# Output products of an attention kernel from split float32r operands, with the second half of a pair reordered

**Profiler page.** The page is one execution under the profiler, slowest core; times in us unless marked ns, Lnnn a source line. Parts: engine busy times, 40 slices in busy tenths (PEclk is TensorE's granted clock), DMA queues, the critical chain, the costliest instruction groups (busy, mean ns, idle before and its releaser), DMA issues.

```text
span 556.1 us, 21296 instructions
## 1 busy us (share of the span) xinstructions
PE 520.5 (94%) x8966; PEld 403.8 (73%) x8966; DVE 399.3 (72%) x1242; ACT 292.0 (52%) x844; POOL 175.0 (31%) x236
## 2 busy tenths in 40 slices
PE   4686998899999999999999999999999999999975
PEld 4474876678777777778787778777877777787844
DVE  6766767577676859595968687777767685859574
ACT  1436646538282736465554636373828273746452
POOL 6682001514242322324241515151424232332231
PEclk9599999999999999999999999999999999999989
DMA  8910008735261708080807152443425160700002
GB/s 285 356 64 1 1 2 345 292 139 207 91 255 41 305 13 334 3 340 5 336 10 284 63 227 118 182 166 142 203 99 246 59 287 19 327 4 11 4 2 77
DMA packets 19679, 82.65 MB, mean 149 GB/s; under 512 B 4736, under 2 KB 8960, under 8 KB 11008
## 3 DMA queue, kind: packets, MB, share of 16 engines
q1 hardware_dynamic: 19584, 81.29, 37.4%
HBM read 80.24 MB, written 1.05 MB: 146 GB/s over the span
## 4 chain that ended last, share of the span: by engine, by line
PE 83%; DVE 8%; issue 5%; ACT 2%; DMA 1%; POOL 0%; SPq 0%; DVEq 0%; ACTq 0%
PE bank L439 24%; PE bank L457 11%; PE bank L574 11%; PE bank L604 11%; PE bank L542 7%; PE bank L564 6%; PE bank L594 3%; DVE turned_o L1051 2%; PE bank L448 2%; PE bank L586 2%; PE bank L625 2%; PE bank L522 1%; PE bank L631 1%; PE bank L509 1%; DVE xr_xn L891 1%
## 5 line engine op out<-in xcount | busy, mean ns | idle before, releaser
L392 POOL TENSOR_TENSOR prob_pad<-prob_pad,rloc 128x384 f32<-128x384 f32 (+1 forms) x128 | 99.7, 800 | 300.5 <-DVE rloc L1040 299.3
L775 ACT ACTIVATE prob_pad<-s_neg,ncol 128x192 f32<-128x192 f32 (+1 forms) x256 | 112.1, 440 | 50.2 <-DVE ncol L1009 49.3
L1009 DVE CUSTOM_DVE_ANT_0 s_neg<-bank,mask_l 128x192 f32<-128x192 f32 (+1 forms) x256 | 74.3, 346 | 21.1 <-PE bank L542 19.5
L911 DVE TENSOR_TENSOR kvb<-bank,pos_T 64x512 f32<-64x512 f32 x124 | 85.2, 687 | 3.6 <-PE bank L439 0.8
L439 PE MATMUL bank<-xr_h,pw_h 128*128 128x512 f32 x192 | 80.8, 421 | 5.4 <-issue 3.8
L1046 DVE TENSOR_TENSOR acc<-acc,bank 128x512 f32<-128x512 f32 x64 | 44.0, 687 | 49.5 <-PE bank L604 49.5
L439 PE MATMUL bank<-xr_l,pw_h 128*128 128x512 f32 x192 | 75.9, 395 | 0.0
L439 PE MATMUL bank<-xr_h,pw_l 128*128 128x512 f32 x192 | 75.5, 393 | 0.0
L457 PE MATMUL bank<-conv_w,kvb 128*32 128x64 f32 x4096 | 71.8, 221 | 2.4 <-issue 2.3
L457 PEld LDWEIGHTS bank<-conv_w,kvb 128*32 128x32 f32 x4096 | 60.7, 110 | 16.6 <-issue 15.2
L791 ACT COPY turned_o<-bank 128x512 f32<-128x512 f32 (+1 forms) x112 | 57.6, 560 | 18.1 <-PE bank L574 12.7
(11 more groups left out here) (157 smaller groups left out, 823.2 us busy)
## 6 DMA issues: line engine op xcount, KB each, us to landing
conv_w<-in_conv_dram SPq DMA_DIRECT2D x64, 1024.0 KB, 9.7
proj_w<-in_proj_dram SPq DMA_DIRECT2D x16, 384.0 KB, 3.4
raw<-in_w_dram SPq DMA_DIRECT2D x2, 1024.0 KB, 10.9
out_w<-in_L_attn_w_out_dram SPq DMA_DIRECT2D x16, 128.0 KB, 2.1
acc<-in_L_attn_inp_dram SPq DMA_DIRECT2D x4, 256.0 KB, 3.6
pos_T<-in_pos_dram SPq DMA_DIRECT2D x1, 1024.0 KB, 7.8
out_dram<-acc SPq DMA_DIRECT2D x4, 256.0 KB, 2.2
conv_b<-in_bias_dram SPq DMA_DIRECT2D x16, 16.0 KB, 12.2
```

Of the source, the lines that this page charges most:

```text
L392: pool.tensor_tensor(out=prob[:, b % 4, :, lo:KW], in0=prob[:, b % 4, :, lo:KW], in1=rloc[:, b].unsqueeze(2).broadcast_to([P, 2, KW - lo]) ...
L775: act.activation(prob[:, b % 4, h, lo:KW], s_neg[:, b % 2, h, lo:KW], ACT.Exp, bias=ncol[:, b, h:h + 1], scale=-1.0, accum_out=lsum[:, b, ...
L911: dve.tensor_tensor(out=kvb[r, :, c:c + NB // 2], in0=ps[r, :].rearrange("p (n t) -> p t n", t=CBS), in1=pos, op=ALU.add).then_inc(bd2_rea ...
L1009: ins = dve.tensor_tensor_reduce(out=s_neg[:, b % 2, h, lo:KW], in0=p_sim[h][:, (b % 2) * 256 + lo:(b % 2) * 256 + KW], in1=mask_l[:, 1 if ...
```

**Old kernel.**

| what | before |
|---|---|
| median of 3 runs | 560.33 us (559.7 to 562.89) |
| profiled execution, own time | 557.84 us |
| span of its profile | 556.1 us |
| granted TensorE clock | 0.984 of full |
| TensorE matmul busy | 520.5 us (94%) |
| TensorE weight load busy | 403.8 us (73%) |
| VectorE busy | 399.3 us (72%) |
| ScalarE busy | 292.0 us (52%) |
| GpSimd busy | 175.0 us (31%) |
| output products (`y`), matmul busy | 62.1 us, 256 instructions |

**Reference program.**

```python
x = rms_norm(inp, rms_w)
q, k, v = split(x @ w_qkv)
ck = einsum('bhnti,hoit->bhno', k_blocks + k_pos, kc_w) + kc_b      # cv likewise
comp = softmax(mask(q @ ck.T * SCALE)) @ cv
local = local_attention(q, k, v)
out = (cw[..., 0:1] + cw[..., 1:2]) * local + cw[..., 2:3] * comp
out = out.transpose(0, 2, 1, 3).reshape(b, n, H * DH)
return out @ w_out
```

**Modification.** The output is no longer copied once in float32. ScalarE copies each half of `p_o` to `o_h` in float32r, and VectorE writes what is left, `p_o - o_h`, to `o_l`. GpSimd splits the rows of `w_out` in the same way into `ow_h` and `ow_l`. Each product becomes three float32r products: `o_h*ow_h + o_h*ow_l + o_l*ow_h`. The second half of a pass is put in another order: `comp_turn`, `turn_probs(2)` and `comp_out(0)` come earlier, `pv(3)` and the last quarter of the convolution stand between `y0` and `y1`, and the lists of the other engines follow. VectorE takes one of the two copies of turned probabilities in step 3 as well as in step 2, and GpSimd splits the projection's weights later.

```diff
--- before.py
+++ after.py
@@ -97,9 +97,12 @@
         with ExitStack() as early:
             w1_T = sb("w1_T", [P, KT, DFF], F32R, at=early)
             w2_T = sb("w2_T", [P, FT, DIM], F32R, at=early)
-        turned_o = sb("turned_o", [P, 2, 2, 4 * P])
-        prob_T = turned_o[:, 0].rearrange("p s (c b h n) -> p s c b h n", c=2, b=2, h=2)
-        o_T = turned_o[:, 1]
+        turned_pt = sb("turned_pt", [P, 2, 4 * P])
+        prob_T = turned_pt[:].rearrange("p s (c b h n) -> p s c b h n", c=2, b=2, h=2)
+        o_h = sb("o_h", [P, 2, 4 * P], F32R)
+        o_l = sb("o_l", [P, 2, 4 * P], F32R)
+        ow_h = sb("ow_h", [P, DIM], F32R)
+        ow_l = sb("ow_l", [P, DIM], F32R)
         ncol = sb("ncol", [P, T, 2])
         lsum = sb("lsum", [P, T, 2])
         rinv = sb("rinv", [P, T, 2])
@@ -114,7 +117,6 @@
         c_l = sb("c_l", [P, T * 2])
         c_r = sb("c_r", [P, T * 2])
         c_g = sb("c_g", [P, T * 2])
-        keeps_w2_T_clear = sb("keeps_w2_T_clear", [P, 128])
         pc_T = sb("pc_T", [P, S], F32R)
         conv_s = sb("conv_s", [P, DH])
         ck_bd = sb("ck_bd", [P, 2 * NB])
@@ -188,7 +190,7 @@
         sim_done, sim_read, exp_done = sem("sim_done"), sem("sim_read"), sem("exp_done")
         r_ready, p_ready, pt_done, pt_evac = sem("r_ready"), sem("p_ready"), sem("pt_done"), sem("pt_evac")
         pv_done, o_evac = sem("pv_done"), sem("o_evac")
-        comp_done = sem("comp_done")
+        comp_done, oh_ready, ow_split = sem("comp_done"), sem("oh_ready"), sem("ow_split")
 
         step_begun, split_begun = sem("step_begun"), sem("split_begun")
         stored = sem("stored")
@@ -394,16 +396,19 @@
 
                 scale(0)
                 scale(1)
+                pool.wait_ge(outw_in[s], (i + 1) * 16)
+                pool.wait_ge(filled[1], pr.p * (RING_PER_PAIR // 2) + RING0 // 2)
+                pool.tensor_copy(out=ow_h[:], in_=out_w[s][:]).then_inc(ow_split, 1)
+                pool.wait_ge(ow_split, pr.p * 2 + 1)
+                pool.tensor_tensor(out=ow_l[:], in0=out_w[s][:], in1=ow_h[:], op=ALU.subtract).then_inc(ow_split, 1)
                 scale(2)
                 scale(3)
-                if split:
-                    pool.wait_ge(filled[1], pr.ordinal("q1"))
-                    pool.wait_ge(pc_ready, pr.p + 1)
-                    split_high(s, i + 1, 0)
-                    split_high(s, i + 1, 1)
                 scale(4)
                 scale(5)
                 if split:
+                    pool.wait_ge(filled[1], pr.ordinal("q1"))
+                    split_high(s, i + 1, 0)
+                    split_high(s, i + 1, 1)
                     split_low(s, pr.p + 2, 0)
                     split_low(s, pr.p + 2, 1)
                 scale(6)
@@ -601,11 +606,12 @@
                     def f(ps):
                         for m in range(2):
                             c = (2 * (j % 2) + m) * P
-                            last = pe.matmul(ps[:, m * DIM:(m + 1) * DIM], o_T[:, half, c:c + P], out_w[s][:], start=True, stop=True)
+                            for n, (x, w) in enumerate(((o_h, ow_h), (o_h, ow_l), (o_l, ow_h))):
+                                last = pe.matmul(ps[:, m * DIM:(m + 1) * DIM], x[:, half, c:c + P], w[:], start=(n == 0), stop=(n == 2))
                         return last
 
                     pe.wait_ge(o_evac, p * 2 + (half + 1 + FREE_BANK))
-                    pe.wait_ge(outw_in[s], (i + 1) * 16)
+                    pe.wait_ge(ow_split, p * 2 + 2)
                     item(f"y{j}", f)
 
                 pe.wait_ge(conv_evac, p + 1)
@@ -649,24 +655,23 @@
                 turn_probs(1)
                 pv(0)
                 sims(p, s, 3)
+                comp_turn()
+                turn_probs(2)
                 if prep:
                     conv(nx, 16, 32)
                 pv(1)
-                comp_turn()
-                turn_probs(2)
+                comp_out(0)
                 if prep:
                     conv(nx, 32, 48)
-                comp_out(0)
-                if prep:
                     sims(p + 1, nx, 0)
                 pv(2)
                 turn_probs(3)
                 comp_out(1)
                 y(0)
+                pv(3)
+                if prep:
+                    conv(nx, 48, CBS).then_inc(conv_done, 1)
                 y(1)
-                pv(3)
-                if prep:
-                    conv(nx, 48, CBS).then_inc(conv_done, 1)
                 y(2)
                 y(3)
 
@@ -787,8 +792,13 @@
                     act.wait_ge(pt_done, p * T + (2 * step + 2 + FREE_PT))
                     act.wait_ge(pv_done, p * T + (2 * step + FREE_PV))
                     lo = 0 if step else 128
-                    for sub in range(1 if step == 2 else 2):
-                        act.copy(turned_o[:, 0, sub, lo:], p_pt[sub][:, lo:]).then_inc(pt_evac, 1)
+                    for sub in range(1 if step > 1 else 2):
+                        act.copy(turned_pt[:, sub, lo:], p_pt[sub][:, lo:]).then_inc(pt_evac, 1)
+
+                def o_high(half):
+                    act.wait_ge(comp_done, p * 2 + half + 1)
+                    act.wait_ge(pv_done, p * T + (4 * half + 4 + FREE_PV))
+                    act.copy(o_h[:, half], p_o[:]).then_inc(oh_ready, 1)
 
                 def built(n):
                     act.wait_ge(bd2_ready, p * 8 + (2 * n + 4))
@@ -832,15 +842,17 @@
                 if prep:
                     evac("t0")
                 turned(1)
+                evac("c0")
                 exps(p, 6)
                 exps(p, 7)
-                evac("c0")
                 turned(2)
+                o_high(0)
                 if prep:
                     exps(p + 1, 0)
                 turned(3)
                 if prep:
                     exps(p + 1, 1)
+                o_high(1)
 
             act.wait_ge(consts, 4)
             exps(0, 0)
@@ -1045,15 +1057,14 @@
                     a = acc[:, 2 * j:2 * j + 2].rearrange("p b c -> p (b c)")
                     dve.tensor_tensor(out=a, in0=a, in1=ring[j % 2][:], op=ALU.add).then_inc(emptied[j % 2], 1)
 
-                def o_out(half):
-                    dve.wait_ge(comp_done, p * 2 + half + 1)
-                    dve.wait_ge(pv_done, p * T + (4 * half + 4 + FREE_PV))
-                    dve.tensor_copy(o_T[:, half], p_o[:]).then_inc(o_evac, 1)
-
-                def turned_2():
-                    dve.wait_ge(pt_done, p * T + (6 + FREE_PT))
-                    dve.wait_ge(pv_done, p * T + (4 + FREE_PV))
-                    dve.tensor_copy(turned_o[:, 0, 1], p_pt[1][:]).then_inc(pt_evac, 1)
+                def o_low(half):
+                    dve.wait_ge(oh_ready, p * 2 + half + 1)
+                    dve.tensor_tensor(out=o_l[:, half], in0=p_o[:], in1=o_h[:, half], op=ALU.subtract).then_inc(o_evac, 1)
+
+                def turned_back(step):
+                    dve.wait_ge(pt_done, p * T + (2 * step + 2 + FREE_PT))
+                    dve.wait_ge(pv_done, p * T + (2 * step + FREE_PV))
+                    dve.tensor_copy(turned_pt[:, 1], p_pt[1][:]).then_inc(pt_evac, 1)
 
                 dve.wait_ge(sel_done, p + 1)
                 for h in range(2):
@@ -1089,23 +1100,24 @@
                                          in1=c_g[:].unsqueeze(2).broadcast_to([P, 2 * T, NB]), op=ALU.mult))
                 link_c(dve.tensor_copy(c_p[:, :, 0:3:2], c_f[:].unsqueeze(2).broadcast_to([P, T, 2, 2 * NB])))
                 dve.tensor_tensor(out=c_p[:, :, 1], in0=c_f[:], in1=c_p[:, :, 0], op=ALU.subtract).then_inc(pc_ready, 1)
+                row_scale(4, 2)
                 if prep:
                     evac("t1")
-                row_scale(4, 2)
                 scores(p, 6)
+                evac("c1")
                 scores(p, 7)
-                evac("c1")
-                turned_2()
+                turned_back(2)
                 row_scale(6, 2)
-                o_out(0)
+                o_low(0)
                 if prep:
                     scores(p + 1, 0)
                     scores(p + 1, 1)
+                turned_back(3)
                 y_add(0)
+                o_low(1)
+                if prep:
+                    conv_out(p + 1, pr.nxt, pr.nxt_use)
                 y_add(1)
-                o_out(1)
-                if prep:
-                    conv_out(p + 1, pr.nxt, pr.nxt_use)
                 y_add(2)
                 y_add(3)
                 assert c[0] == CCHAIN and l[0] == LCHAIN, (c, l)
```

More of the change, by code:

```diff
@@ L665, in pair @@
                 y(0)
-                y(1)
                 pv(3)
@@ L669, in pair @@
                     conv(nx, 48, CBS).then_inc(conv_done, 1)
+                y(1)
                 y(2)
@@ L1103, in pair @@
                     scores(p + 1, 1)
+                turned_back(3)
                 y_add(0)
-                y_add(1)
-                o_out(1)
+                o_low(1)
                 if prep:
                     conv_out(p + 1, pr.nxt, pr.nxt_use)
+                y_add(1)
                 y_add(2)
```

**Effect.** New time over old: 0.9871, so faster.

The changed kernel takes 553.91 us (median of 4 runs, 553.34 to 554.62) against 561.13 us (median of 4, 559.7 to 562.89) for the kernel before: 7.2 us less, a ratio of 0.9871 with a 95% interval of 0.9837 to 0.9904. Measured again beside the kernel before, unchanged, it gave 0.9866 (0.9832 to 0.9899).

A forecast was written before the change was run, and what follows sets the result against it. TensorE, busy 94% of the span, was taken as the bound. Terms 9.0 - 1.6 - 1.5 gave 6 us, up to 10 with fewer waits; 9 was chosen, so 551.5 us, 80% range 546 to 557.5.

The forecast's parts named there:

- the output products take less of TensorE's time: Output items on TensorE: two items cost 1.44 us in place of 1.72, 0.56 us less per pair, 9.0 over sixteen.
- the longer way out of PSUM: Before pv(2) and y2: ScalarE copy plus VectorE subtraction take 0.6 to 0.7 us more, covered by the new order.
- the strongest way to a slower end: New chain late at pv(2), y2 and y3 by 0.5 us each: 1.5 us per pair, 24 us, about 575 us.
- waits together nothing: A new wait of about 0.3 us at y3 is offset by waits that go elsewhere in the new order.
- Setting y1 apart from y0: Output items on TensorE: separating y1 from y0 gives back perhaps 0.1 us per pair, an estimate.
- The last pair: Final pair, with no convolution to hide the output's chain: a loss of 1 to 2 us, once.
- the 0.13 us that y2 seemed to wait for the old copy: Before y2: old copy ended 0.13 us after the convolution's last matmul; a like wait was expected to remain.
- a gain of 10 with waits taken away: Whole kernel: up to 10 us gained if the new order takes away 0.25 us of waits per pair.

**Why the prediction was right in its time, and where its terms were off.**

The forecast was 551.5 us, 9 us less, within 546 to 557.5 us; it became 553.9 us, 7.2 us less.

**The main cause of the gain: the output products take less of TensorE's time.** The bound was read rightly. Sixteen matmul records per pair at 0.215 us became twenty-four at 0.12 us, forecast as 0.56 us less per pair. With the three products put into the old order, the four output items (y0 to y3) took 3.13 us in place of 3.75: 0.62 us less, 0.06 of it at the starts and ends of the groups. That TensorE bounds the pair was shown by leaving out one of the three products: the pair fell by 0.71 us of the 0.96 us that eight starts are worth, and the kernel by 9.3 us; the missing 0.25 us went into a longer halt at y3 (0.66 us between starts in place of 0.43). The Trainium skill ("FP8 and Floating Point Precision", section TensorE Precision Notes) says that true FP32 takes four passes through the array, and reduced-precision FP32 reads operands truncated; the traces are in line with the four passes, in that a float32 product takes 2 x 0.215 = 0.43 us here, 3.6 times the 0.12 us of a float32r product of the same shape.

**The order was necessary, and by itself worth nothing.** The prediction said that the longer way out of PSUM (ScalarE's copy of 0.59 us, then VectorE's subtraction of 0.69 us) would be covered by what now stands before pv(2), the third step's probabilities times values, and before y2, the two that need it finished. That is shown from both sides. With the old order and the new products the kernel took 570.23 us, slower than before by 1.5% (1.1 to 1.9%): TensorE waited 0.62 us more before pv(2) and 0.51 us more before y2, both on the subtraction. With the new order and the old float32 products it took 561.49 us, a ratio of 1.0009. In the changed kernel these waits are at most 0.1 us in the pairs before the last. So the strongest way to a slower end was the right one to name, with 1.1 us per pair in place of the 1.5 us that it assumed.

**The step that was mis-sized: waits together nothing.** The prediction saw that `y3` might wait 0.3 us for the ring bank that `y1` fills, and let gains elsewhere cancel it. The wait is real, 0.31 us in every pair but the last (0.43 us between starts in place of 0.12), and the first matmul after it loses another 0.08. What was saved before pv(2) is 0.14 us (less in two of fifteen pairs), and before y2 nothing; a third term, unforeseen, is 0.05 us more behind `turn_probs(2)`. The four items therefore took 3.53 us, 0.22 us less than before and not 0.56, and the pair fell by 0.31 us. With y1 moved ahead of the convolution's last quarter the halt vanished, the pair fell by another 0.19 us and the kernel took 550.68 us, 3.2 us less than the changed one. The whole 0.39 us did not come back, since y1 then stands alone and lasts 0.91 us for six matmuls of 0.12.

**Setting y1 apart from y0 cost nothing, where 0.1 us was charged.** In the changed kernel y1 joins y2 and y3, so there are two groups as before. Without the halt and its 0.08 us the four items would take 3.53 - 0.39 = 3.14 us, an estimate from these figures, against the 3.13 us of the same products in the old order. Only a third group costs something: 0.19 us where y1 stood alone.

**The last pair costs nothing.** A loss of 1 to 2 us was charged for it, since no convolution hides the chain there. From its first instruction to the end of the program it took 27.26 us before and 27.25 us after, at granted clocks of 0.92 and 0.94. The wait does appear: `comp_out(0)` to pv(2) grew from 1.28 to 2.76 us. But `comp_out(0)` started 0.84 us earlier in its pair (14.10 us after the pair's start in place of 14.94), and from pv(2) to the end the new order and the cheaper products took 0.7 us less.

**The pair that was read was not typical.** The pair of 30.06 us in the trace held 0.9 us of irregular delay; the steady pair is 29.17 us. The sum did not use the length. But the 0.13 us that y2 seemed to wait for the old copy, and that was expected to remain, belonged to this pair alone: there the copy came late (no row tells why), and in the steady pair it ends 0.15 us before y2 starts. So nothing could be gained before y2. A comparison of one pair before and one after would have shown 1.2 us per pair, four times the steady gain.

**What the steady gain does not explain.** Fifteen pairs at 0.31 us are 4.7 us of the 7.2. Another 1.5 us per execution lie outside the steady length, of which the changed kernel had less in both pairs of profiles (4.75 and 4.96 us against 6.22 and 6.51): 0.4 to 0.6 us of that in pair 0, the rest mostly in slow convolution quarters of the later pairs. In those later pairs the excess is 1.6 to 2.2 us in the three profiles of kernels with float32 products (one of them in the new order) and 0.4 to 1.0 us in the five with float32r products (one in the old order). In these eight profiles it goes with the products and not with the order; why is not known. The last microsecond is of the size of the scatter of the prologue (pair 0 begins between 85.07 and 87.77 us in the same kernel) and of the end.

**How much of the hit was luck.** The sum itself gave 6 us: 0.46 us for each of sixteen pairs, less 1.5 for the last pair. The 9 us of the forecast were a choice between that and a gain of 10 with waits taken away, and those waits did not go. Measured were 0.31 us per pair, nothing for the last pair, and about 2.5 us that no term of the sum holds. The steady gain alone would have given 561.1 - 4.7 = 556.4 us, still inside the range; that the time came closer to 551.5 us is luck. The sum's own 6 us lay nearer to the 7.2 measured than the 9 did.

**What to carry to other kernels.**

Price matmuls by the distance between their starts at the same shape and type; busy sums and record lengths of overlapped matmuls can rise while the time falls. When an exchange makes the way out of PSUM longer, put the work that covers it in the same step: here the cheaper product alone made the kernel slower and the order alone did nothing. In a ring of two banks, look at the item two places back, and leave room for its read and for what lies before and after the read: here an addition of 0.69 us held y3 until 1.03 us after the start of y2, whose matmuls need 0.72 us. Before reading a wait from one iteration, see whether that iteration has the usual length.

**What the runs showed of the hardware.**

- float32 128x256 products are recorded as two matmuls whose starts lie 0.215 us apart; float32r ones of the same shape, with a new 128x128 weight each, start every 0.12 us, and those of 512 columns every 0.23 us.
- A group of 128x128-weight matmuls behind a convolution costs about 0.1 us for its first matmul (0.22 us to the next start) and 0.09 us when it ends, so splitting a run of items in two costs about 0.2 us.
- The 64 records of a convolution quarter take 1.03 us nearly always, but 1.2 to 3.5 us in a few places; both profiles of the kernel before have them in the pairs 0, 3 and 9, the first also in pair 7 and the second in pair 13 (1.84 us), so they are not wholly random. Nothing run here tells why.
